# Attention, feed-forward and Sinkhorn on one core: wider multiplications, unsplit scores, and a normalisation on halves

### What does this kernel compute?

```python
# layer 1 attention: 32 heads of 16, 8 key/value heads, 8 blocks of 128 tokens attend within themselves
v = (value @ Wv).reshape(b, sk, NUM_KV_HEADS, HEAD_DIM)
...
# layer 1 feed-forward: router and low-rank experts, one product of 128 + 8 columns
logits = jnp.einsum('bsd,ed->bse', x, router_W)
mid = jnp.einsum('bsd,edr->bser', x, lora_A)
...
# layer 3 attention: one head of 512
Q = jnp.einsum('btx,dx->btd', text, Wq) + bq
K = jnp.einsum('bpx,dx->bpd', features, Wk) + bk
attn = jax.nn.softmax(jnp.einsum('btd,bpd->btp', Q, K) * scale, axis=-1)
attended = jnp.einsum('btp,bpd->btd', attn, features)
...
# layer 3 feed-forward: 50 Sinkhorn iterations on a 4 x 4 matrix per token
u = -jax.nn.logsumexp(Z + v[..., None, :], axis=-1)
v = -jax.nn.logsumexp(Z + u[..., :, None], axis=-2)
```

### Which lines change?

It changes four places.

In the second attention (`attn1_stage`) the product of the values is computed transposed, with the weights stationary and 512 tokens moving, then copied to SBUF, turned by PE in 128 x 128 pieces, and split from there:

```diff
@@ -1004,13 +1007,18 @@
             pe.wait_ge(s.w_split, 1)
-            for b in range(NB):
+            for half in range(2):
                 for k in range(KC):
-                    last = mm3(pe, PT[:, b // 4, tile_of(b % 4)], part(M.cT, slice(None), k, tile_of(b)),
-                               part(w_v, slice(None), k), k == 0, k == KC - 1)
+                    last = mm3(pe, PT[:, half, :], part(w_v, slice(None), k),
+                               part(M.cT, slice(None), k, slice(half * HALF, (half + 1) * HALF)), k == 0, k == KC - 1)
                 last.then_inc(s.v_made, 1)
             project(0, 1, 0, (0, 1))
             project(0, 0, 0, (0, 1))
+            for half in range(2):
+                pe.wait_ge(s.vT_copied, half + 1)
+                for b in range(4 * half, 4 * half + 4):
+                    last = pe.transpose(TURNED_V[:, half, tile_of(b % 4)], vT[:, tile_of(b)], M.ident[:])
+                last.then_inc(s.v_turned, 1)
             project(0, 1, 1, (0, 1))
             score(0, 0)
...
@@ -1084,12 +1092,16 @@
             for half in range(2):
-                act.wait_ge(s.v_made, NB // 2 * (half + 1))
-                act.activation(v[:, 4 * half:4 * half + 4, :, 0, :],
-                               PT[:, half, :].rearrange("p (b h d) -> p b h d", b=4, d=HD), ACT.Copy).then_inc(s.v_val_hi, 1)
+                act.wait_ge(s.v_made, half + 1)
+                act.activation(vT[:, half * HALF:(half + 1) * HALF], PT[:, half, :], ACT.Copy).then_inc(s.vT_copied, 1)
             act.wait_ge(s.mask_loaded, 16)
             hi_k(0, 0, range(QUAD))
             hi_q(0, 0)
+            for half in range(2):
+                act.wait_ge(s.v_turned, half + 1)
+                act.activation(v[:, 4 * half:4 * half + 4, :, 0, :],
+                               TURNED_V[:, half, :].rearrange("p (b h d) -> p b h d", b=4, d=HD),
+                               ACT.Copy).then_inc(s.v_val_hi, 1)
...
@@ -1175,14 +1187,15 @@
+            dve.wait_ge(s.mask_loaded, 16)
+            lo_k(0, 0, range(QUAD))
+            lo_q(0, 0)
             for half in range(2):
                 dve.wait_ge(s.v_val_hi, half + 1)
...
-            dve.wait_ge(s.mask_loaded, 16)
-            lo_k(0, 0, range(QUAD))
-            lo_q(0, 0)
```

In the experts' product (`ffn1_stage`) the two parts of the weights lie side by side, so that high x high and high x low become one multiplication of 272 columns; low x high follows with 136. VectorE adds the two halves of the result:

```diff
@@ -1249,8 +1264,10 @@
                 for k in range(KC):
-                    last = mm3(pe, M.bank[b % 2][:, 0:MID + E], part(M.nT, slice(None), k, tile_of(b)),
-                               part(w_mid, slice(None), k), k == 0, k == KC - 1)
+                    pe.matmul(M.bank[b % 2][:, 0:2 * (MID + E)], M.nT[0][:, k, tile_of(b)],
+                              w_mid[:, k].rearrange("p s n -> p (s n)"), start=k == 0, stop=False)
+                    last = pe.matmul(M.bank[b % 2][:, 0:MID + E], M.nT[1][:, k, tile_of(b)], w_mid[:, k, 0],
+                                     start=False, stop=k == KC - 1)
...
@@ -1284,14 +1301,14 @@
-            act.activation(w_mid[0][:], raw_mid[:], ACT.Copy).then_inc(s.mid_hi, 1)
+            act.activation(w_mid[:, :, 0], raw_mid[:], ACT.Copy).then_inc(s.mid_hi, 1)
...
             for b in range(NB):
                 act.wait_ge(s.mid_made, b + 1)
-                act.activation(mid[:, b, :], M.bank[b % 2][:, 0:MID + E], ACT.Copy).then_inc(s.mid_copied, 1)
+                act.activation(from_lo[:, b, :], M.bank[b % 2][:, MID + E:2 * (MID + E)], ACT.Copy).then_inc(s.lo_copied, 1)
...
@@ -1308,10 +1325,14 @@
-            for w, raw, hi, split in ((w_mid, raw_mid, s.mid_hi, s.mid_split), (w_base, raw_base, s.base_hi, s.base_split),
-                                      (w_b, raw_b, s.b_hi, s.b_split)):
+            dve.wait_ge(s.mid_hi, 1)
+            dve.tensor_tensor(w_mid[:, :, 1], raw_mid[:], f32(w_mid[:, :, 0]), ALU.subtract).then_inc(s.mid_split, 1)
+            for w, raw, hi, split in ((w_base, raw_base, s.base_hi, s.base_split), (w_b, raw_b, s.b_hi, s.b_split)):
                 dve.wait_ge(hi, 1)
                 dve.tensor_tensor(w[1][:], raw[:], f32(w[0][:]), ALU.subtract).then_inc(split, 1)
+            for b in range(NB):
+                dve.wait_ge(s.lo_copied, b + 1)
+                dve.tensor_tensor(mid[:, b, :], M.bank[b % 2][:, 0:MID + E], from_lo[:, b, :], ALU.add).then_inc(s.mid_copied, 1)
             dve.wait_ge(s.expert_loaded, 16)
```

In the last attention (`attn3_stage`) the projections keep three multiplications, but q, k, the probabilities and the features are held unsplit in float32, each product of theirs is one multiplication, and the features arrive in one transfer:

```diff
-        kT = S.pair("kT", [P, KC, TOK])
+        kT = S.sb("kT", [P, KC, TOK])
...
-        qT = S.pair("qT", [P, KC, TOK])
+        qT = S.sb("qT", [P, KC, TOK])
+        features = S.sb("features", [P, NB, D])
...
@@ -2387,13 +2406,7 @@
-                    sp.wait_ge(s.w_split, 1)
-                if b >= 2:
-                    sp.wait_ge(s.f_split, b - 1)
-                sp.dma_start(raw_f[:, b % 2, :], A["ctx"][b]).then_inc(s.f_loaded, 16)
-                sp.wait_ge(s.f_loaded, 16 * (b + 1))
+            sp.dma_start(features[:], A["ctx"].rearrange("b p d -> p b d")).then_inc(s.f_loaded, 16)
 
         @block.tensor
         def _(pe):
...
@@ -2413,17 +2426,17 @@
                 for k in range(KC):
-                    last = mm3(pe, SCORES[b % 2][:, 0:P], part(qT, slice(None), k, tile_of(b)),
-                               part(kT, slice(None), k, tile_of(b)), k == 0, k == KC - 1)
+                    last = pe.matmul(SCORES[b % 2][:, 0:P], qT[:, k, tile_of(b)], kT[:, k, tile_of(b)],
+                                     start=k == 0, stop=k == KC - 1)
...
@@ -2432,12 +2445,12 @@
-                pe.wait_ge(s.pT_split, b + 1)
-                pe.wait_ge(s.f_split, b + 1)
+                if b == 0:
+                    pe.wait_ge(s.f_loaded, 16)
+                pe.wait_ge(s.pT_copied, b + 1)
                 if b >= 2:
                     pe.wait_ge(s.y_added, b - 1)
-                mm3(pe, Y[b % 2], part(pT, slice(None), b % 2), part(feat, slice(None), b % 2), True, True
-                    ).then_inc(s.y_made, 1)
+                pe.matmul(Y[b % 2], pT[:, b % 2], features[:, b], start=True, stop=True).then_inc(s.y_made, 1)
...
@@ -2453,41 +2466,31 @@
-            def hi_f(b):
-                act.wait_ge(s.f_loaded, 16 * (b + 1))
+            def copy_p(b):
+                act.wait_ge(s.turned, b + 1)
                 if b >= 2:
                     act.wait_ge(s.y_made, b - 1)
-                act.activation(feat[0][:, b % 2, :], raw_f[:, b % 2, :], ACT.Copy).then_inc(s.f_hi, 1)
-
-            def hi_p(b):
-                act.wait_ge(s.turned, b + 1)
-                act.activation(pT[0][:, b % 2, :], PT[b % 2][:, 0:P], ACT.Copy).then_inc(s.pT_hi, 1)
+                act.activation(pT[:, b % 2, :], PT[b % 2][:, 0:P], ACT.Copy).then_inc(s.pT_copied, 1)
 
             hi_w(0)
             act.wait_ge(s.bias_ready, 1)
             for n, (i, c, half) in enumerate(UNITS):
                 act.wait_ge(s.proj_made, n + 1)
-                if n >= 2:
-                    act.wait_ge(s.proj_split, n - 1)
-                act.activation(biased[:, n % 2, :], M.bank[n % 4], ACT.Identity, scale=1.0 if i else SCALE,
+                act.activation(dst[i][:, c, half * HALF:(half + 1) * HALF], M.bank[n % 4], ACT.Identity,
+                               scale=1.0 if i else SCALE,
                                bias=(bias[:, 1, c:c + 1] if i else bias_q[:, c:c + 1])).then_inc(s.biased, 1)
-                act.wait_ge(s.biased, n + 1)
-                act.activation(dst[i][0][:, c, half * HALF:(half + 1) * HALF], biased[:, n % 2, :],
-                               ACT.Copy).then_inc(s.proj_hi, 1)
                 if n < KC:
...
@@ -2504,24 +2507,10 @@
             for n, (i, c, half) in enumerate(UNITS):
-                tokens = slice(half * HALF, (half + 1) * HALF)
-                dve.wait_ge(s.proj_hi, n + 1)
-                dve.tensor_tensor(dst[i][1][:, c, tokens], biased[:, n % 2, :], f32(dst[i][0][:, c, tokens]),
-                                  ALU.subtract).then_inc(s.proj_split, 1)
```

In the last feed-forward (`ffn3_stage`) each VectorE step of the Sinkhorn iterations is issued as two, one on tiles 0 to 3 and one on tiles 4 to 7, each half with a semaphore of its own:

```diff
@@ -2777,28 +2763,48 @@
+            def half_step(half, ins):
+
+                ins.then_inc(half.stepped, 1)
+                half.steps += 1
...
                 for k in range(iterations):
                     last = k == iterations - 1
                     if k:
-                        step(dve.tensor_tensor(scaled_E[:], E[:], along_cols(by_col), ALU.mult))
-                    step(dve.tensor_reduce(row_sum[:], (scaled_E if k else E)[:], AX.X, ALU.add))
-                    dve.reciprocal(by_row[:], row_sum[:]).then_inc(s.rows_done if last else s.small, 1)
-                    if last:
-                        dve.wait_ge(s.rows_done, n + 1)
-                    else:
-                        steps[0] += 1
-                        dve.wait_ge(s.small, steps[0])
-                    step(dve.tensor_tensor(scaled_E[:], E[:], along_rows(by_row), ALU.mult))
-                    step(dve.tensor_reduce(col_sum[:], flipped(scaled_E), AX.X, ALU.add))
-                    dve.reciprocal(by_col[:], col_sum[:]).then_inc(s.cols_done if last else s.small, 1)
-                    if last:
```

(97 more changed lines are left out.)

### What does the profiler show before the change?

How to read it: one execution, slowest core, us unless ns; L and a number is a source line. 1 busy time by engine, 2 the same in 40 slices (tenths; PEclk the granted TensorE clock), 3 DMA queues, 4 the chain that set the end, 5 groups by cost and what they waited for, 6 DMA issues and landing times. The chain is left out here.

```text
span 2636.2 us, 35854 instructions
## 1 busy us (share of the span) xinstructions
PE 2264.6 (86%) x12278; PEld 1897.1 (72%) x12278; DVE 1715.3 (65%) x3125; ACT 1218.8 (46%) x3694; POOL 325.1 (12%) x398
## 2 busy tenths in 40 slices
PE   5999999999699989997899999999998697188632
PEld 4888888888488877776788888888887575176520
DVE  6777777777433336776446556466467788974588
ACT  4665656665322216774144444345443336445322
POOL 1222222222100000000001111011010110000000
PEclk9999999999799978997799999999999798598566
DMA  3100011100111000000110000010000300001000
GB/s 145 41 28 31 25 41 41 41 1 1 48 45 44 31 24 13 12 4 25 40 41 33 18 25 33 18 41 33 17 1 1 120 13 1 0 0 72 27 0 32
DMA packets 25678, 79.39 MB, mean 30 GB/s; under 512 B 3504, under 2 KB 9392, under 8 KB 20144
## 3 DMA queue, kind: packets, MB, share of 16 engines
q1 hardware_dynamic: 25520, 77.31, 8.4%
HBM read 75.20 MB, written 2.10 MB: 29 GB/s over the span
## 5 line engine op out<-in xcount | busy, mean ns | idle before, releaser
L57 PE MATMUL banks<-m_nT_hi,a_w_q_hi 128*128 128x256 f32 x512 | 149.7, 292 | 5.0 <-DVE a_w_q_lo L1726 4.8
L519 ACT ACTIVATE a_probs<-a_probs,a_neg_max 128x128 f32<-128x128 f32 x256 | 99.8, 391 | 103.0 <-DVE a_neg_max L630 103.0
L59 PE MATMUL banks<-m_nT_hi,a_w_q_lo 128*128 128x256 f32 x512 | 144.4, 282 | 0.0
L58 PE MATMUL banks<-m_nT_lo,a_w_q_hi 128*128 128x256 f32 x512 | 144.0, 281 | 0.0
L1619 ACT ACTIVATE a_pT_hi<-banks 128x1024 fp32r<-128x1024 f32 x64 | 65.7, 1027 | 143.0 <-PE banks L1490 143.0
L1711 DVE TENSOR_TENSOR a_pT_lo<-banks,a_pT_hi 128x1024 fp32r<-128x1024 f32 x64 | 78.3, 1224 | 68.9 <-ACT a_pT_hi L1619 68.9
L1591 ACT ACTIVATE a_probs<-banks,a_neg_max 128x256 f32<-128x256 f32 x256 | 117.5, 478 | 9.7 <-DVE a_neg_max L1679 9.1
L57 PE MATMUL banks<-a_w_o_hi,a_oT_hi 128*128 128x512 f32 x288 | 115.9, 402 | 2.3 <-DVE a_oT_lo L647 1.4
L57 PE MATMUL banks<-a_w_q_hi,m_nT_hi 128*128 128x512 f32 x256 | 108.0, 422 | 10.9 <-DVE a_w_q_lo L584 9.5
L59 PE MATMUL banks<-a_w_o_hi,a_oT_lo 128*128 128x512 f32 x288 | 115.2, 400 | 0.0
L58 PE MATMUL banks<-a_w_o_lo,a_oT_hi 128*128 128x512 f32 x288 | 114.9, 399 | 0.0
(11 more groups left out here) (468 smaller groups left out, 7601.3 us busy)
## 6 DMA issues: line engine op xcount, KB each, us to landing
a_raw_q<-in_L_xattn_Wq SPq DMA_DIRECT2D x16, 1024.0 KB, 4.9
a_raw_o<-in_L_xattn_Wo SPq DMA_DIRECT2D x16, 1024.0 KB, 4.9
f_raw_gu<-in_L_ffn_Wgu SPq DMA_DIRECT2D x7, 1024.0 KB, 4.9
a_raw_kv<-in_L_xattn_Wkv SPq DMA_DIRECT2D x12, 512.0 KB, 5.6
f_weights<-in_L_ffn_gate_up SPq DMA_DIRECT2D x22, 256.0 KB, 5.9
f_raw_d<-in_L_ffn_Wd SPq DMA_DIRECT2D x7, 512.0 KB, 3.5
f_weights<-in_L_ffn_down SPq DMA_DIRECT2D x11, 256.0 KB, 3.2
m_x<-in_x SPq DMA_DIRECT2D x1, 2048.0 KB, 8.4
```

What stands on the lines that cost most here:

```text
L57: pe.matmul(out, sh, mh, start=first, stop=False)
L58: pe.matmul(out, sh, ml, start=False, stop=False)
L59: return pe.matmul(out, sl, mh, start=False, stop=last)
L519: act.activation(probs[:, h, :], probs[:, h, :], ACT.Exp, bias=neg_max[:, h:h + 1], accum_out=sums[:, h:h + 1]).then_inc(s.exped, 1)
```

### How long did it take before?

| | |
|---|---|
| median of 3 runs | 2640.49 us (2639.49 to 2643.38) |
| the profiled execution, its own time | 2638.71 us |
| its span | 2636.2 us |
| PE busy | 2264.6 us (86%), 12278 multiplications |
| VectorE (DVE) busy | 1715.3 us (65%), 3125 instructions |
| ScalarE (ACT) busy | 1218.8 us (46%) |
| GpSimd (POOL) busy | 325.1 us (12%) |
| HBM traffic over the span | 29 GB/s |

### What did the forecast say?

The prediction took all four changed places to lie on the serial path and priced each from its own stretch: -14 - 6 - 16 - 21 = -57 us, giving 2583 us, range 2568 to 2602.

### Did it help?

New time over old: 0.976, so faster.

| | before | after |
|---|---|---|
| median | 2641.93 us (2639.49 to 2645.97, 4 runs) | 2578.22 us (2574.59 to 2584.64, 4 runs) |
| span of the profiled execution | 2636.2 us | 2574.4 us |
| PE busy | 2264.6 us | 2222.9 us |
| VectorE busy, instructions | 1715.3 us, 3125 | 1687.6 us, 3392 |
| ScalarE busy | 1218.8 us | 1207.1 us |

The ratio is 0.976 with a 95% interval of 0.9736 to 0.9784: 63.7 us less.

A forecast was written before the change was run, and what follows sets the result against it.

The forecast's parts named there:

- the Sinkhorn term: Sinkhorn's 49 iterations: half steps in pairs cut an iteration from 2.18 to about 1.72 us, about -21 us.
- the values' term: Second attention's values: 97 narrow multiplications (21.0 us) become 24 of 512 columns (6 to 8 us), about -14 us.
- the term of the last attention: Last attention's score part, 33.7 us for eight blocks: fewer multiplications, no splitting subtractions, about -16 us.
- the term that was mis-sized: Experts' product: 97 multiplications become 64 at about 0.21 us each, plus a microsecond for queued adds, about -6 us.
- bound by PE at half clock: Last attention's score blocks before the change: 4.2 us each, with PE at half clock as the limit.
- The price of an unsplit multiplication: Last attention: an unsplit 512-column multiplication priced at its 593 ns median, so PE needs near 2 us a block.
- The strongest way to a slower kernel: Half steps cost full steps, Sinkhorn +105 us; unsplit multiplications cost double, 14 us: about 2723 us; slower by over 0.2%: 0.02.
- The other half of that case: Last attention, within the slower case: unsplit multiplications cost twice what the median says, 14 us.

### Why was the prediction right?

The forecast was 2583 us with a range of 2568 to 2602; 2578.22 us were measured, against 2641.93 before. Its four terms, for the values' product, the experts' product, the last attention and the Sinkhorn normalisation, each taken from its own stage, were -14, -6, -16 and -21 us; the stages measured -14.0, -9.5, -16.9 and -20.8 us. With the Sinkhorn steps alone put back to whole ones the kernel took 2597.85 us, 19.6 more, so that this term and the sum of the other three add up. The total was right for reasons of different worth: the Sinkhorn term had the right mechanism, the values' term the right price for a clock whose rise it did not explain, and the term of the last attention had the right size partly by luck, as told below.

**The main cause.** The largest gain, 20.8 us, is the Sinkhorn normalisation: a whole step of 128 elements takes 286 to 376 ns and the next one, which depends on it, starts some 35 ns later, 2.16 us an iteration of six. Two independent half steps overlap (two take 0.34 to 0.43 us, and the next pair starts 0.26 to 0.34 us after the first), 1.72 us an iteration. 49 x 0.44 us is 21.6 us; the stretch as a whole, with its renewals from the logarithms, gave 20.8. The forecast took about 0.25 us a pair from steps that already ran on halves in the kernel before and estimated the others at 0.3; the pairs measured 0.26 to 0.29, and 0.34 for the reduction of the columns. Its own prices make 3 x 0.25 + 3 x 0.3 = 1.65 us an iteration, not the 1.72 that it states and that was measured, and 49 x (2.18 - 1.72) is 22.5 us, not 21: the mechanism carried over, the exact match did not come out of the arithmetic. The gain is overlap and does not come from smaller pieces as such: a half step alone takes 210 to 253 ns, so two in a row without overlap would be longer than a whole one. And on quarters, pieces of 32 elements, an iteration took 2.19 us, as long as with whole steps, and the kernel 2600.04 us. The Trainium skill, "VectorE: DVE Perf Modes", section "The DRAIN you can't avoid", says that the next operation waits until the pipeline has emptied, with or without a semaphore, and that an operation that is not held starts earlier. The trace agrees with both halves of this: a dependent whole step starts 35 ns after the one before it ends, and an independent half step starts before its neighbour ends. The Trainium skill's section "Rules for kernel authors" of the same page, "VectorE: DVE Perf Modes", advises to minimise the count of operations. Here twice the count was 20.8 us faster, and the measurement decides.

**The values' product, stage forecast and measured at 14 us.** In the kernel before, multiplications of 128 columns were 0.21 us apart at a granted clock of 0.50. The forecast priced the wide ones from projections that ran at full clock elsewhere, and did not say what would lift the clock here. A run shows it: with the same number of multiplications and each made to stream its columns twice, the product fell from 20.5 to 14.0 us, and the mean clock rose from 0.50 to 0.78. The rest, 14.0 to 7.0 us, comes with the fewer and wider multiplications. Part of that is when the clock rises: 2.7 us in, where the run with doubled columns had it after 5.9 us. In three of the other kernels with the same product it rose after 5.7 us, and the product took 8.4 to 8.5 us. The projection that follows also starts at full clock. The Trainium skill, "TensorE: Matmul & The Clock Gate", section "Wait — 56ns, not 53.3ns?", gives 106.7 ns between cold multiplications of 128 columns. The multiplications there are of bf16; these fp32r ones, each with its own weight load, were 213 ns apart at a clock of 0.50 in this trace, as far apart as ones of 256 columns at that clock.

**The experts' product, stage forecast 6 us, measured 9.5.** This is the term that was mis-sized. The forecast priced the 64 multiplications left at the old 0.21 us each, which holds the clock at its old level, although the term before it had let wider multiplications run at full clock. The first 37 multiplications did run at 0.50, 8.9 us, with a wait of 0.4 us for VectorE's adds where 1 us had been forecast; then the clock went to 0.98 and the last three tiles took 0.95 us each, against 1.76 for a tile of the same code at the low clock and 2.56 in the kernel before. The product as a whole took 12.1 us in place of 20.6, and about 1 us more came from the product behind it, whose first five multiplications no longer run at half clock. Here too a run with more columns had more clock: with the narrower half of the multiplications widened from 136 to 272 columns, more work, the product was 1.1 us shorter (mean clock 0.74 against 0.63). In the kernel before, with all 96 made 272 wide, it took 14.7 us against 20.6.

**The last attention, forecast 16 us, measured 16.9, for reasons that were partly wrong.** The forecast called it bound by PE at half clock. That was true of the 3.97 us a block that the kernel before took, PE busy for 25.8 of 27 us. But close under it lay another limit. In the kernel before with doubled columns, which lifts the clock and removes no step, PE was idle a third of the time and a block still took 3.52 us: a ring through ScalarE and VectorE, in which the splitting of the features sat between one block's maximum and the next. That run gained 3.7 us in this stage. The change takes the splitting and most of the multiplications out, and a block takes 1.87 us: from the first score to the next normalisation that is another 11.9 us, and 1.3 us more lie ahead of the first score, where PE now waits 0.8 us in place of 2.2. No run put the splitting alone back; that it is the larger part is read from the timeline. The fewer score multiplications are worth 2.8 us at full clock: with twelve put back the stage took 85.8 us against 83.0.

The price of an unsplit multiplication was wrong too, and here the forecast had luck. It took the 593 ns duration of one record for the cost of one 512-column multiplication and put PE near 2 us a block. The profile has two records for every unsplit float32 multiplication, and the 512-column one costs 0.87 us at full clock, more than the three fp32r ones that it replaced (3 x 0.23 us). And near 2 us is a price at full clock: 22 of the 32 records that it was read from lie in a stretch at 1.00, while the stage was said to be bound at half clock, and nothing in the forecast lifts it. An estimate for the old half clock from the spacings of these traces is 8 x 0.21 + 2 x 0.87 + 0.2 = 3.6 us of PE a block, which would have left 8 x (3.97 - 3.6) = 3 us of the gain in the blocks. The clock turned out full, and a block took 1.87 us. The forecast size rests on a full clock that it had no reason for.

**What was ruled out.** The strongest way to a slower kernel was that each half step would cost as much as the whole one. A half step took 210 to 253 ns against 286 to 376, and overlapped its neighbour. The other half of that case, unsplit multiplications at twice the 593 ns, came true in part: 0.87 us is 1.5 times 593 ns, 8 x 0.28 = 2.2 us in all.

**What stays open.** Why the clock fell in the last attention of the kernel before, and not in the one after. Before, it fell 2.2 us after scores of 128 columns began behind 2.2 us of idle PE. With doubled scores behind the same idle time it stayed at 1.00 for the next 26 us. With scores of 128 columns put back into the kernel after, behind 0.8 us of idle time and with a busier PE, it did not fall either. No run changed the idle time alone, and what brings the clock down was not found.

### What carries over to other kernels?

Where a chain of small dependent VectorE steps has a second independent half, interleave two pieces; four were no better than one here. Price the pair from steps of that size in the same trace. Before a stage is called bound by PE at half clock, try streaming dummy columns in its narrow multiplications: here that lifted the clock without removing a step, and showed what the next bound was, a two-engine ring at 3.52 us under a PE at 3.97. A forecast that prices new instructions from a stretch at full clock has to say why its own stretch will have it. Look at how many records of the profile one multiplication makes before its duration is taken for its cost.

### What did the runs show of the hardware that was not expected?

- More work can be faster: in the kernel before, streaming every narrow operand twice in 288 multiplications made it 19.4 us faster (2638.97 to 2619.55 us, ratio 0.9927), with mean granted clocks of 0.78 and 0.81 in two products where they had been 0.50.
- fp32r multiplications of 128 and of 256 columns, each with a weight load, were 0.111 and 0.118 us apart at full clock, and both 0.213 us at half clock.
- An unsplit float32 multiplication appears as two records: 0.11 us each at 128 columns and 0.43 us each at 512, at full clock.
- One float32 VectorE step in four pieces of 32 elements takes 0.31 to 0.47 us, in two of 64 elements 0.26 to 0.34 us, and whole 0.32 to 0.41 us.
